# Third layer's attention: a quad's value products issued together, and turned probabilities copied three chunks by VectorE and two by ScalarE

### What is the reference?

```python
def _L2_xattn_ref(image_embeds, latents, ln1_g, ln1_b, ln2_g, ln2_b, Wq, Wkv, Wo):
    ...
    x = layer_norm(image_embeds, ln1_g, ln1_b)
    l = layer_norm(latents, ln2_g, ln2_b)
    q = l @ Wq
    kv_in = jnp.concatenate([x, l], axis=1)
    kv = kv_in @ Wkv
    ...
    w = jnp.einsum('bhqd,bhkd->bhqk', q * scale, k * scale)
    w = jax.nn.softmax(w.astype(jnp.float32), axis=-1).astype(q.dtype)
    out = jnp.einsum('bhqk,bhkd->bhqd', w, v)
    out = out.transpose(0, 2, 1, 3).reshape(B, S_lat, INNER)
    return out @ Wo
```

### Which lines change?

The value products of a quad are all issued in the first unit of the next quad, behind its turning; the other three units issue none. `SPLIT` goes from 2 to 3: VectorE copies chunks 0 to 2 of a unit (128 x 384) instead of 0 and 1 (128 x 256), and ScalarE copies chunks 3 and 4 in one instruction of 128 x 256, where it copied chunks 2 and 3 and then the 77 rows of chunk 4. ScalarE takes a head pair's sums two units earlier in its program order. Four columns are added to the table of constants, which nothing shown reads.

```diff
--- before.py
+++ after.py
@@ -44,7 +44,7 @@
...
-                   ("l3f_ln1_b", 1), ("l3f_ln2_g", 1), ("l3f_ln2_b", 1), ("l3f_bq", 1), ("l3f_bk", 1), ("slot_mask", 4), ("shift_row", 4),
+                   ("l3f_ln1_b", 1), ("l3f_ln2_g", 1), ("l3f_ln2_b", 1), ("l3f_bq", 1), ("l3f_bk", 1), ("head_of_group", 4), ("slot_mask", 4), ("shift_row", 4),
...
@@ -1561,7 +1561,7 @@
     H, D = 16, 64
     HP = H // 2
     CH = NT + 1
-    SPLIT = 2
+    SPLIT = 3
     PU = 2 * NT
     U = 2 * PU
     QUADS = U // 4
@@ -1782,25 +1782,23 @@
                             if c == SPLIT - 1 or c == CH - 1:
                                 ins.then_inc(turned, 1)
 
-                    def sums(turn, quad, chunks):
+                    def sums(turn, quad):
                         pair, i = quad // PQ, quad % PQ
                         n = b * BU + turn * U + quad * 4 + 3
-                        if 0 in chunks:
-                            hold(pe, dve_took, 1 + n + 1)
-                            hold(pe, act_took, 1 + n + 1)
-                            if i == 0:
-
-                                hold(pe, v_placed, b * HP + turn * 2 + pair + 1)
-                                hold(pe, taken, b * HP + turn * 2 + pair + 1)
-                        for c in chunks:
+                        hold(pe, dve_took, 1 + n + 1)
+                        hold(pe, act_took, 1 + n + 1)
+                        if i == 0:
+
+                            hold(pe, v_placed, b * HP + turn * 2 + pair + 1)
+                            hold(pe, taken, b * HP + turn * 2 + pair + 1)
+                        for c in range(CH):
                             n = P if c < NT else CTX
                             for j in range(2):
                                 ins = nc.tensor.matmul(ps[j * D:(j + 1) * D, 6, i * 2 * P:(i + 1) * 2 * P],
                                                        v_place[0:n, pair, c, j * D:(j + 1) * D],
                                                        probsT[0:n, quad % 2, j, c, :], start=(c == 0),
                                                        stop=(c == CH - 1), tile_position=(0, j * D))
-                        if CH - 1 in chunks:
-                            ins.then_inc(summed, 1)
+                        ins.then_inc(summed, 1)
 
                     def turn_inverse(turn, pair):
                         hold(pe, widened, b * HP + turn * 2 + pair + 1)
@@ -1818,22 +1816,21 @@
                     scores(0, 1)
                     hold(pe, act_copied, b * ACT_OUT + ACT_OUT)
                     hold(pe, dve_copied, b * DVE_OUT + DVE_OUT)
-                    SUMMED = ((0, 1), (2,), (3,), (4,))
 
                     def body(turn, first, last):
                         for u in range(U):
                             ahead(scores, turn, u + 2, last)
                             turn_probs(turn, u)
-                            if u >= 4:
-                                sums(turn, u // 4 - 1, SUMMED[u % 4])
-                            elif not first:
-                                sums(turn - 1, QUADS - 1, SUMMED[u % 4])
+                            if u >= 4 and u % 4 == 0:
+                                sums(turn, u // 4 - 1)
+                            elif u == 0 and not first:
+                                sums(turn - 1, QUADS - 1)
                             if u == PU + 3:
                                 turn_inverse(turn, 0)
                             elif u == 3 and not first:
                                 turn_inverse(turn - 1, 1)
                         if last:
-                            sums(turn, QUADS - 1, range(CH))
+                            sums(turn, QUADS - 1)
                             turn_inverse(turn, 1)
 
                     turns(pe, body)
@@ -1889,8 +1886,8 @@
 
                         hold(act, summed, QUADS - 1 + b * (BU // 4) + turn * QUADS + u // 4)
                         out = turned_place(u)
-                        nc.scalar.copy(out[:, SPLIT:NT, :], ps[:, 5, 0:(NT - SPLIT) * P].rearrange("p (c n) -> p c n", n=P))
-                        nc.scalar.copy(out[0:CTX, NT, :], ps[0:CTX, 5, (NT - SPLIT) * P:(CH - SPLIT) * P]).then_inc(act_took, 1)
+                        nc.scalar.copy(out[:, SPLIT:CH, :],
+                                       ps[:, 5, 0:(CH - SPLIT) * P].rearrange("p (c n) -> p c n", n=P)).then_inc(act_took, 1)
 
                     def take_sums(turn, pair):
                         hold(act, summed, QUADS + b * (BU // 4) + turn * QUADS + (pair + 1) * PQ)
@@ -1903,9 +1900,9 @@
                         for u in range(U):
                             ahead(exponentials, turn, u + 1, last)
                             copy_last(turn, u)
-                            if u == PU + 3:
+                            if u == PU + 1:
                                 take_sums(turn, 0)
-                            elif u == 3 and not first:
+                            elif u == 1 and not first:
                                 take_sums(turn - 1, 1)
 
 
...
+    column["head_of_group"] = np.kron(np.eye(4, dtype=np.float32), np.ones((32, 1), np.float32))
```

### What did one profiled run look like?

The page is one execution under the profiler, slowest core; times in us unless marked ns, Lnnn a source line. Parts: engine busy times, 40 slices in busy tenths (PEclk is TensorE's granted clock), DMA queues, the critical chain, the costliest instruction groups (busy, mean ns, idle before and its releaser), DMA issues. The chain is left out here.

```text
span 2222.6 us, 44014 instructions
## 1 busy us (share of the span) xinstructions
PE 1856.4 (84%) x13022; PEld 1275.7 (57%) x13022; DVE 1387.2 (62%) x2920; ACT 1184.8 (53%) x2514; POOL 637.5 (29%) x567
## 2 busy tenths in 40 slices
PE   5589799767887777999899899899779699998452
PEld 4457556557777776566566566566545533334452
DVE  5633576499999996654555555555488677774321
ACT  4223364055555554886787687587347336664120
POOL 2100110265555552342332233233111311110334
PEclk9879899689999998999999999999889889999597
DMA  2200000000000000000000000000200000000101
GB/s 95 102 1 0 0 1 0 1 1 1 0 0 0 0 0 1 1 1 2 2 1 1 2 2 1 2 2 1 80 25 0 1 1 1 1 1 1 46 10 56
DMA packets 18735, 24.74 MB, mean 11 GB/s; under 512 B 1995, under 2 KB 15759, under 8 KB 17807
## 3 DMA queue, kind: packets, MB, share of 16 engines
q1 hardware_dynamic: 17551, 20.65, 2.8%
q0 software_dynamic: 1024, 2.10, 0.3%
HBM read 17.63 MB, written 5.11 MB: 10 GB/s over the span
## 5 line engine op out<-in xcount | busy, mean ns | idle before, releaser
L1388 PE MATMUL ps<-l1f_diagonal,l1f_chosen 128*128 128x128 f32 x2048 | 261.1, 290 | 92.1 <-DVE l1f_chosen L1507 92.1
L1388 PEld LDWEIGHTS ps<-l1f_diagonal,l1f_chosen 128*128 128x128 f32 x2048 | 251.6, 204 | 109.9 <-issue 94.4
L1352 POOL TENSOR_TENSOR l1f_sums<-l1f_sim 128x2048 f32<-128x2048 f32 x64 | 239.1, 3738 | 120.2 <-DVE l1f_chosen L1507 114.2
L1507 DVE SCALAR_TENSOR_TENSOR l1f_chosen<-l1f_sums,l1f_top,l1f_chosen 128x1024 f32<-128x1024 f32 x128 | 269.5, 2146 | 3.7 <-issue 1.9
L1955 DVE COPY l2x_probsT<-ps 128x256 f32<-128x256 f32 x256 | 108.7, 424 | 235.8 <-PE ps L1781 235.6
L1884 ACT ACTIVATE product_keys<-ps,l2x_neg_max 128x589 f32<-128x589 f32 x256 | 193.0, 754 | 66.8 <-DVE l2x_neg_max L1949 60.0
L1949 DVE TENSOR_REDUCE l2x_neg_max<-ps 128x1 f32<-128x589 f32 x256 | 194.4, 761 | 12.7 <-PE ps L1766 11.3
L2506 DVE TENSOR_REDUCE l3f_neg_max<-ps 128x2 f32<-128x1024 f32 x128 | 156.6, 1226 | 67.3 <-PE ps L2388 67.2
L1691 POOL TENSOR_TENSOR l2x_q_low<-early_experts,l2x_q_high 64x512 fp32r<-64x512 f32 x128 | 162.4, 1269 | 111.0 <-ACT l2x_q_high L1858 96.6
L1798 PE MATMUL ps<-l2x_probsT,product_keys 128*64 128x256 f32 (+1 forms) x1280 | 192.0, 398 | 1.0 <-ACT l2x_probsT L1893 1.0
L1781 PE MATMUL ps<-ident,product_keys 128*128 128x128 f32 (+1 forms) x1280 | 189.4, 278 | 1.3 <-ACT product_keys L1884 1.3
(11 more groups left out here) (428 smaller groups left out, 3507.6 us busy)
## 6 DMA issues: line engine op xcount, KB each, us to landing
early_experts<-in_l0f_w SPq DMA_DIRECT2D x2, 1024.0 KB
early_experts<-in_l3f_w SPq DMA_DIRECT2D x1, 2048.0 KB, 7.8
product_keys<-in_l3f_w SPq DMA_DIRECT2D x1, 2048.0 KB, 12.9
sorted_rows<-zeros SPq DMA_DIRECT2D x1, 1472.0 KB, 16.8
l3m_rows<-sorted_rows SPq DMA_DIRECT2D x4, 320.0 KB, 4.4
product_keys<-in_l1f_wq SPq DMA_DIRECT2D x1, 1024.0 KB, 7.1
product_keys<-in_l1f_wqT SPq DMA_DIRECT2D x1, 1024.0 KB, 9.0
sorted_y<-l3m_y SPq DMA_DIRECT2D x2, 512.0 KB, 3.2
```

The source lines that it names most:

```text
L1352: nc.gpsimd.tensor_tensor(sums[:, p].rearrange("p h (i j) -> p h i j", i=K), sim[:, slot, h:h + 2, :].unsqueeze(3).broadcast_to([P, 2, K, K]),
L1388: ins = nc.tensor.matmul(turned_banks(slot)[:, c * P:(c + 1) * P], chosen[:, p, h % 2, c * P:(c + 1) * P], diagonal[:, slot, h, :], start= ...
L1507: ins = nc.vector.scalar_tensor_tensor(out=chosen[:, p, h, :], in0=sums[:, p, h, :], scalar=top[:, slot, 2 * p + h, TOP - 1:TOP], in1=chos ...
```

### How fast was the old version?

| what | value |
|---|---|
| median of 3 runs | 2226.67 us (2224.5 to 2227.19) |
| the profiled execution: time, span | 2224.46 us, 2222.6 us |
| its mean granted TensorE clock | 0.925 |
| units of this attention | 256, from about 911 to 1576 us |
| from 1080 to 1220 us (140 us): TensorE busy | 136.92 us |
| the same: VectorE busy, ScalarE busy | 78.52 us, 108.41 us |
| the same: granted TensorE clock | 1.00 |

### What happened to the run time?

The edit cost 2.4% of the run time.

The changed kernel takes 2280.36 us (median of 4, 2278.78 to 2282.91), the kernel before 2226.55 us (median of 4). The ratio is 1.0244, 95% interval [1.0227, 1.0262]: 53.8 us slower. The profiled execution has a span of 2278.6 us, 56.0 us more than before.

What follows compares the result with a forecast made beforehand. TensorE was taken to set the pace before, the two-unit loop through the exponential afterwards, with gathered products added on top. Longer quads (34 us) plus ScalarE's copies (12 us) made 46 us slower: 2272 us, range 2238 to 2300.

Steps and rivals of the forecast that it cites:

- The loop of 3.83 us for two units: Scores, turning, VectorE's copy, maximum, exponential, scores again: claimed to lengthen from 3.57 us to about 3.83 us for two units.
- ScalarE's other copies: Copies of queries and sums falling between exponential and ready maximum: up to 1 us in each of some 30 head pairs, counted 12 us.
- The quad of 8.87 us: A changed quad: 3.83 us for two units, 1.45 less 0.1 to next scores, 1.39 to the products, 2.30 for these.
- 0.58 + 4 x 0.43: Five value-product chunks issued together on TensorE: claimed 2.30 us, where the four pieces took 2.75 us.
- The longer copy: VectorE's copy in the loop, 384 columns instead of 256: claimed 0.13 to 0.21 us more on 0.42.
- the 0.56 us a quad: Growth of each of 60 quads, 8.87 us against 8.31: claimed 34 us in all.
- The sum of 46 us: Whole forecast loss: 34 us from 60 longer quads plus 12 us from ScalarE's copies of queries and sums.
- The other side: VectorE and ScalarE get ahead during products, hiding the loop behind TensorE: quad 7.3 to 7.5 us, kernel near 2172; faster: 0.11.
- 7.3 us: TensorE's own need per quad with products together and three changes between kinds of matmul gone: about 7.3 us.

### Why was the prediction right, and where its terms were off?

- **The main cause.** Before, the value products filled the time in which TensorE waits for the exponential that frees a scores buffer. That wait belongs to a loop of two units: scores, turning, VectorE's copy, its maximum, the exponential, and scores again. Issued together, the products stand outside the loop and are added to it. With the products together alone the kernel took 2262.18 us (ratio 1.0153), and TensorE's wait for the exponential ahead of its scores rose from 11.6 to 66.7 us; in the whole change it is 79.8 us and the kernel 2280.36 us. With maximum and exponential cut to 128 of 589 keys, the changed kernel fell by 49.5 us and the kernel before by 12.6 us. With VectorE's maximum put ahead of its copy, and no work removed, the changed kernel fell to 2261.52 us.
- **The loop of 3.83 us for two units held.** The prediction added a third turned chunk and a longer copy to 3.57 us read before. It measured 3.84 us (scores at 1033.14 and at 1036.98) in a quad free of ScalarE's other copies.
- **The quad of 8.87 us held** where ScalarE has nothing else to copy: 8.91 us, of which the products are 2.31 us, as forecast from 0.58 + 4 x 0.43. Such a quad comes once in a batch; the other 13 took 9.04 to 9.46 us.
- **The longer copy.** It was put at 0.13 to 0.21 us more and measured 0.134 us (558 against 424 ns). The Trainium skill, page "VectorE: DVE Perf Modes", section "The TRN2 errata", gives a copy from PSUM 120 cycles plus its elements, these divided by the factor of the perf mode, at 0.96 GHz. By that, with a factor of 1, an estimate is 525 ns for 384 elements; the trace shows 558 ns, and the measurement decides. With the products in four pieces the new split cost nothing measurable (2228.93 us, ratio 1.0005 [0.9991, 1.0019]), since the copy then lay beside the products. With the products together, the new split and the earlier copy of sums cost 18 us; within the batches the traces give 6.8 us to the split and 6.9 us to the copy of sums.
- **ScalarE's other copies** were forecast to add up to 1 us a pair of quads, and counted as 12 us in all. A pair of quads grew from 16.99 to 18.49 us on average, 1.50 us. The quad free of these copies grew from 8.29 to 8.91 us, 0.62 us, and twice that leaves 0.26 us a pair, 8 us in 30 pairs. So this term was somewhat too large and the 0.56 us a quad somewhat too small; for the 56 quads within batches the two together forecast 42.6 us, and 42.1 us were measured. That this agrees so closely is luck in part. In the changed kernel a copy of sums (0.59 us) and one of queries (0.61 us) stand ahead of the exponential: the maximum is ready at 1314.18 us, and the exponential starts at 1314.66 us. With the copies of sums put back two units later the quads became 7 us shorter in all, but no gain in the time could be measured (ratio 1.0232 [1.0194, 1.0271]).
- **The missing term is the ends of the batches.** The sum of 46 us counted 60 quads and nothing else, and 53.8 us were measured. In the traces, which are 56.0 us apart, the 56 quads within batches account for 42.1 us, and the way from the last quad of a batch into the next, or to the output projection, for another 13.6 us. In a batch's last two units TensorE has no scores left to make and waits for VectorE's copy and for exponentials; before, three of the five chunks stood in and just ahead of those gaps. Now they are done ahead, and the gaps stand empty: from one set of products to the last of the batch it is 7.86 us instead of 6.39, about 1.5 us in each batch. The longer loop also shows in a batch's first four units, 12.34 us instead of 11.84. The rest, some 5 to 6 us, goes with a lower granted clock at three of the four ends. The value products at two of them took 1.7 and 2.2 us longer, and the next batch's projections at another 14.65 us from start to start of the next group instead of 12.95.
- **The other side, a quad of 7.3 to 7.5 us,** did not come. TensorE's products did get cheaper (192.0 to 156.3 us busy). The Trainium skill, page "TensorEngine Tiling (Array Packing)", section "Key Properties", says that changing the tiling mode drains TensorE; the trace agrees as far as it goes: TensorE's weight loads stand idle for 0.16 us before each set of products and for 0.39 us behind it, and three of four such pairs are gone. But even with maximum and exponential cut to 128 keys a quad took 8.20 us without ScalarE's copies of sums and 9.06 us with them, so that a smaller loop alone does not free TensorE. It then waits for emptied turning banks and for exponentials held up by copies. How low TensorE's own demand is was not measured; 7.3 us stays an estimate.

The rows of the changed kernel on which the point about ScalarE's copies rests:

```profile
1313.40 0.59 ACT L1895 COPY early_experts<-ps 128x512 f32<-128x512 f32 x1
1313.42 0.76 DVE L1946 TENSOR_REDUCE l2x_neg_max<-ps 128x1 f32<-128x589 f32 x1
...
1314.02 0.61 ACT L1855 CAST l2x_q_high<-early_experts 64x512 fp32r<-64x512 f32 x1
...
1314.66 0.75 ACT L1881 ACTIVATE product_keys<-ps,l2x_neg_max 128x589 f32<-128x589 f32 x1
...
1315.65 0.52 PE L1766 MATMUL ps<-l2x_k_stack,l2x_q_high 128*128 128x512 f32 x2 [1.26 <-ACT product_keys L1881]
```

### What carries over to other kernels?

Here a piece of independent work in an engine's program cost nothing extra where it stood in the slack of a dependency loop. Before gathering such pieces to save switches, time the loop in a stretch of the trace where they are absent (here a batch's first four units, 3.57 us for two units) and compare it with the engine's own work without them. If the loop is longer, the gathered work comes on top, and whatever lengthens the loop, once free, now costs too (here 0.13 us of a copy and about 0.1 us of a third turned chunk: nothing measurable before, 6.8 us in the quads afterwards). Count the ends of loops as well, where the same pieces had filled the waits.

### What did the runs show of the hardware?

The granted clock of TensorE fell at ends of batches once the products were gathered. Windows of 30 us of the kernel after around three such ends (busy us of TensorE, its weight loads, VectorE, ScalarE and GpSimd, then the granted clock, DMA share and GB/s):

```profile
1030.00:1060.00 30.00, 25.30 (x180) 18.75 (x181) 15.42 (x27) 13.56 (x35) 2.60 (x5) 0.95 0.00 1
1240.00:1270.00 30.00, 24.19 (x141) 16.31 (x136) 8.65 (x15) 8.51 (x17) 2.66 (x4) 0.94 0.01 3
1420.00:1450.00 30.00, 25.51 (x180) 19.47 (x179) 10.36 (x19) 9.50 (x24) 2.04 (x4) 0.89 0.01 2
```

In the kernel before, and in the two other kernels whose products stay in four pieces, the granted clock is 1.00 over the whole stretch from 911 to 1576 us. In each of the five kernels with the products together it falls at one or more of the four ends. The timeline of TensorE at the first end of the kernel after:

```profile
1053.29 0.74 PE L1781 MATMUL ps<-ident,product_keys 128*128 128x128 f32 x5 [0.66 <-DVE l2x_probsT L1952]
1055.22 0.73 PE L1781 MATMUL ps<-ident,product_keys 128*128 128x128 f32 x5 [1.20 <-ACT product_keys L1881]
1056.72 4.07 PE L1797 MATMUL ps<-l2x_probsT,product_keys 128*64 128x256 f32 x20 [0.77 <-ACT l2x_probsT L1889]
```

Behind three waits of 0.66, 1.20 and 0.77 us the same 20 products take 4.07 us that take 2.38 us elsewhere, as at 1.2 GHz instead of 2.4 GHz for most of them. At the next batch's end they took 2.38 us, and the clock fell only some 13 us later, in the next batch's projections: it was 0.72 from 1260 to 1266 us. At the third end the products took 4.54 us. At the fourth they took 2.38 us again, so the clock does not fall each time.

The Trainium skill, page "TensorE: Matmul & The Clock Gate", section "What's actually happening", says that TensorE's clock is gated by how busy it has been. At the first and third ends the trace agrees: the clock fell right behind waits that had grown. The second fall is less clear. It came behind a stretch in which TensorE was busy for 7.38 of 9 us, and the kernel before passes the like with 7.48 of 9 us at a granted clock of 1.00; why it fell in the one and not in the other stays open.

The kernel after with the copies of sums put back had a granted clock of 0.77 in the window from 1240 to 1270 us, and value products of 4.53 us at the last end as well. That may be what hides its shorter quads in the time; it was not tested.
